# A fused attention and feed-forward kernel: the eight batches written out on every engine instead of a loop with two batches per round

### What does this kernel compute?

```python
# attention, on the normalised x
q_hk = (hidden_q @ Wq.T).reshape(b, s, H, K)
q_big = einsum('bshk,hkq->bshq', q_hk, w_kc_q)
kv_rope = kv_c * cos + rotate_half(kv_c) * sin
q_r = einsum('bshq,hqr->bhsr', q_big, W_qr);  k_r = einsum('bld,hdr->bhlr', kv_rope, W_kr)
attn = softmax(einsum('bhsr,bhlr->bhsl', q_r, k_r))
ctx_c = einsum('bhsl,bld->bhsd', attn, kv_rope)
x = x + einsum('bhsd,hkd->bshk', ctx_c, w_kc_kv).reshape(b, s, H * K) @ Wo.T
# feed-forward, on the normalised x
thought = layer_norm(x)[:, -1, :] @ agg_w + agg_b
4 times: thought = thought + (gelu(layer_norm(thought) @ d1_w + d1_b) @ d2_w + d2_b)
x = x + layer_norm(xn + sigmoid(xn @ gate_w + gate_b) * (thought @ bc_w + bc_b))   # xn: the normalised x
```

### What was edited?

The loop goes: every engine's program is a plain sequence of eight bodies, with `n` a Python integer throughout. With it, all values of waits are constants, the slices by register become plain slices, and the tests `isinstance(n, int)` and `isinstance(g, int)` drop out of `first`, `last` and four conditions. Order, slots, buffers and amounts of the work stay as they were.

```diff
-        def batches(eng, batch):
-
-            batch(0, 0)
-            with eng.Fori(0, (B - 2) // 2) as i:
-                batch(i * 2 + 1, 1)
-                batch(i * 2 + 2, 0)
-            batch(B - 1, 1)
+        def batches(batch):
+
+            for n in range(B):
+                batch(n, n % 2)
 
         def first(n):
-            return isinstance(n, int) and n == 0
+            return n == 0
 
         def last(n):
-            return isinstance(n, int) and n == B - 1
+            return n == B - 1
...
-                if not (isinstance(g, int) and g < 4):
+                if not (g < 4):
                     sp.wait_ge(st_done, g * KT - 3 * KT)
...
-            batches(sp, batch)
+            batches(batch)
...
-                copy(xs[:, bass.ds(m * XB, XB)], u[:, :, :].rearrange("p s m -> p (s m)")).then_inc(x_saved, 1)
+                copy(xs[:, slice(m * XB, (m + 1) * XB)], u[:, :, :].rearrange("p s m -> p (s m)")).then_inc(x_saved, 1)
...
-                    mm = pe.matmul(ps_x[:, 0:S], mw[wi][:, mt, p * 128:(p + 1) * 128], xn_hl[xi][:, bass.ds(n * S + mt * B * S, S)],
+                    mm = pe.matmul(ps_x[:, 0:S], mw[wi][:, mt, p * 128:(p + 1) * 128], xn_hl[xi][:, slice(n * S + mt * B * S, n * S + mt * B * S + S)],
                                    start=(i == 0), stop=(i == len(SPLIT_MT) - 1))
...
-                if not (isinstance(g, int) and g == 0 and j < 3):
+                if not (g == 0 and j < 3):
```

More of the change, by code:

```diff
@@ L351, in batch @@
                             newton(n - 1, ROOT_SLOTS[p, t])
-            batches(pool, batch)
+            batches(batch)
             pool.wait_ge(pv_done, B * TB)
@@ L506, in normalise_u @@
                 for all_, one in ((rs_all, rs), (nm_all, nmu)):
-                    copy(all_[:, bass.ds(m * ST, ST)], one[:, :]).then_inc(kept, 1)
+                    copy(all_[:, slice(m * ST, (m + 1) * ST)], one[:, :]).then_inc(kept, 1)
                 act.wait_ge(x_saved, m + 1)
@@ L515, in gate @@
                 act.wait_ge(post, m * POST_OPS + 9)
-                act.activation(gates[:, bass.ds(m * XB, XB)], z[:, :, :].rearrange("p s m -> p (s m)"),
+                act.activation(gates[:, slice(m * XB, (m + 1) * XB)], z[:, :, :].rearrange("p s m -> p (s m)"),
                                ACT.Tanh, scale=0.5).then_inc(gate_out, 1)
-            batches(act, batch)
+            batches(batch)
             ctx_high(1, NP - 1, B * NP - 1)
@@ L792, in batch @@
                             p_kv(n, par, p, t - LAG)
-            batches(pe, batch)
+            batches(batch)
             g = B * NP - 1
@@ L940, in negate_max @@
                 dve.wait_ge(mx_read, g * MX_OPS + MX_OPS)
-                if not (isinstance(g, int) and g == 0):
+                if not (g == 0):
                     dve.wait_ge(mrow_done, g)
@@ L969, in post_a @@
                 o = m * POST_OPS
-                c = bass.ds(m * XB, XB)
+                c = slice(m * XB, (m + 1) * XB)
                 dve.wait_ge(proj_done, m * ST + ST)
@@ L1045, in batch @@
                                 post_c(n - 1, ps_x[:, :])
-            batches(dve, batch)
+            batches(batch)
             g = B * NP - 1
```

### What does the profiler show before the change?

How to read it: one execution, slowest core, us unless ns; L and a number is a source line. 1 busy time by engine, 2 the same in 40 slices (tenths; PEclk the granted TensorE clock), 3 DMA queues, 4 the chain that set the end, 5 groups by cost and what they waited for, 6 DMA issues and landing times.

```text
span 1165.6 us, 39347 instructions
## 1 busy us (share of the span) xinstructions
PE 1073.1 (92%) x14644; PEld 714.8 (61%) x14644; DVE 886.5 (76%) x1573; ACT 657.9 (56%) x1179; POOL 890.4 (76%) x956
## 2 busy tenths in 40 slices
PE   5799999999999997999999989999999999999361
PEld 4446666666666665666666655666666667667240
DVE  5488888788868885788868776778878786887448
ACT  1546666566656664566656654566656665666322
POOL 0349988798889975898879876898879886878713
PEclk9989999999999998999999998999999999999655
DMA  9120001000100010000100010000100020000002
GB/s 340 48 78 15 21 18 30 16 21 15 30 12 21 18 31 12 14 21 19 30 11 21 17 33 16 9 21 19 30 16 21 15 89 11 15 16 2 1 2 72
DMA packets 42567, 36.37 MB, mean 31 GB/s; under 512 B 7864, under 2 KB 39416, under 8 KB 41920
## 3 DMA queue, kind: packets, MB, share of 16 engines
q1 hardware_dynamic: 41792, 29.49, 8.6%
q10 hardware_dynamic: 576, 4.19, 1.0%
HBM read 17.27 MB, written 2.10 MB: 17 GB/s over the span
## 4 chain that ended last, share of the span: by engine, by line
PE 81%; DVE 8%; issue 4%; DMA 4%; SPq 2%; ACT 1%; POOL 1%; DVEq 0%; ACTq 0%; POOLq 0%
PE ps_s L742 14%; PE ps_s L741 14%; PE ps_m L614 13%; PE ps_o L660 8%; PE ps_o L663 8%; PE ps_o L670 8%; PE ps_x L602 3%; PE ps_x L686 3%; DMA qq<-q_lo 2%; DVE mx L936 2%; PE ps_x L625 2%; SPq L255 1%; PE ps_x L678 1%; PE ps_x L713 1%; DMA plo_all<-wqr_dram 1%
## 5 line engine op out<-in xcount | busy, mean ns | idle before, releaser
L210 POOL TENSOR_TENSOR plo_all<-big 128x512 f16<-128x512 f32 x640 | 689.5, 1096 | 187.7 <-ACT big L469 186.7
L936 DVE TENSOR_REDUCE mx<-ps_m 128x1 f32<-128x512 f32 (+1 forms) x832 | 544.0, 666 | 199.8 <-PE ps_m L614 167.5
L469 ACT ACTIVATE big<-ps_s 128x512 f32<-128x512 f32 x768 | 458.0, 597 | 357.8 <-PE ps_s L742 356.8
L741 PE MATMUL ps_s<-qq,k_hl 128*128 128x512 f16 (+1 forms) x832 | 317.3, 381 | 12.6 <-issue 12.6
L742 PE MATMUL ps_s<-qq,k_hx 96*128 96x512 f16 (+1 forms) x832 | 319.0, 383 | 0.0
L614 PE MATMUL ps_m<-k_hl,qq 128*128 128x512 f16 x768 | 293.8, 383 | 6.7 <-DMA qq<-q_lo 5.5
L660 PEld LDWEIGHTS ps_o<-k,big 128*128 128x128 bf16 x3072 | 186.4, 98 | 122.4 <-issue 2.8
L663 PE MATMUL ps_o<-k,big 128*128 128x64 f16 x3072 | 220.0, 193 | 0.0
L670 PE MATMUL ps_o<-k,plo_all 128*128 128x65 f16 x3072 | 218.8, 193 | 0.0
L660 PE MATMUL ps_o<-k,big 128*128 128x65 f16 x3072 | 218.1, 193 | 0.0
L210 DVE TENSOR_TENSOR plo_all<-big 128x512 f16<-128x512 f32 x128 | 172.4, 1347 | 0.0
(11 more groups left out here) (189 smaller groups left out, 914.8 us busy)
## 6 DMA issues: line engine op xcount, KB each, us to landing
qq<-q_hi SPq DMA_DIRECT2D x256, 32.0 KB, 1.9
qq<-q_lo SPq DMA_DIRECT2D x128, 32.0 KB, 1.9
tables<-kv_dram SPq DMA_DIRECT2D x8, 384.0 KB
big<-wq_dram ACTq DMA_DIRECT2D x1, 2048.0 KB, 14.9
xs<-x_dram SPq DMA_DIRECT2D x4, 512.0 KB, 17.5
big<-wo_t_dram SPq DMA_DIRECT2D x1, 2048.0 KB, 12.9
tables<-d_w_dram SPq DMA_DIRECT2D x2, 1024.0 KB, 6.8
out_dram<-big SPq DMA_DIRECT2D x8, 256.0 KB, 2.2
```

The costliest lines, as they stand in the source:

```text
L210: eng.tensor_tensor(probs_lo(t)[0:r, :], probs(t)[0:r, :], probs_hi(t)[0:r, :], ALU.subtract).then_inc(done, 1)
L469: act.activation(probs(t)[0:r, :], ps_s[0:r, (p * KT + t) % 2, :], ACT.Exp, scale=1.0 / SC).then_inc(p_done, 1)
L741: pe.matmul(ps_s[0:r, j % 2, :], k_hl[par][:, c], qq[p % 4][:, 0, :], start=True, stop=False)
L936: dve.tensor_reduce(o, i, AX.X, ALU.max).then_inc(mx_read, 1)
```

### How fast was the old version?

| | |
|---|---|
| median of 3 runs | 1167.55 us (1167.28 to 1168.71) |
| the profiled execution | 1167.4 us |
| its span, first to last instruction | 1165.6 us |
| mean granted TensorE clock | 0.957 |
| DVE busy | 886.5 us (76%) |
| ACT busy | 657.9 us (56%) |
| POOL busy | 890.4 us (76%) |
| instructions in the profile | 39347 |

### What did the forecast say?

The prediction took PE, busy 92% of the span, as the bound. Two loop returns' 12.60 us idle, 4.86 slower matmuls and 1.53 a stretch later, other terms 0, took 1167.4 to 1148.4 us, range 1145.5 to 1152.0.

### Did it help?

New time over old: 0.9852, so faster.

The change made the kernel faster, and its median lies 1.1 us above the forecast. The median of four runs is 1149.54 us (1148.02 to 1151.74), before it is 1167.41 us (1164.47 to 1168.71, four runs); the ratio is 0.9852, with a 95% interval of 0.9827 to 0.9877. A second measurement, of five runs beside fifteen of the kernel before, gave 1149.45 against 1167.86 us and 0.9843 (0.9825 to 0.9861). The forecast was 1148.4 us with a range of 1145.5 to 1152.0, so both medians lie inside it.

The account below looks back on a forecast made before the run.

Parts of the forecast that it names:

- What bounds: Whole span: PE, busy 92%, sets the pace; only taking away PE's work or idle time helps.
- The two returns, 18.99 us: Loop edges, batches 2 to 3 and 4 to 5: 12.60 us idle, 4.86 slower matmuls, 1.53 one stretch later, all saved.
- The step after a return, 1.53 us: One stretch behind each return: 0.77 and 0.76 us excess, 0.60 of each a wait for the queries' DMA, counted to the return.
- The other engines, 0: Returns on the engines besides PE: hidden under PE's gap and written out too; no other engine takes over.
- Constants, 0: Waits in the loop: register additions lie beside queued work, value 0, bounds 0.5 us loss to 2.4 us gain.
- More code, 0: PE's program of eight bodies instead of four: executed and fetched code about what it was, cost 0.
- rival (d): Straight code starves PE at edges between fetched blocks: slower, 1193.1 us with 13 stalls of 3.44 us; chance 0.03.
- The total, 1148.4: Whole execution: profiled 1167.4 us less 19.0 gives 1148.4 us.
- the other signs named for the profile after: PE slices third to 36th at 9, edge stretches 14.4 to 14.5 us, start and tail within 0.5 us, among others.
- (a): Starts of odd batches: the gap belongs to the place, not the return; 1167.2 us, no change; chance 0.03.
- (b): At the returns: the taken branch's 7.3 us go, but the second stall stays; 1160.1 us; chance 0.06.
- (c): Loop waits: register work was on the path, 19.6 us more gained; 1128.8 us; chance 0.03.

Follow-up runs that it names:

- one return: Kernel before, with batches 0 to 2 and 7 written out and a loop of two rounds for 3 to 6, plus 68 idle instructions on PE: 1158.75 us, ratio 0.9923.
- the short branches: Changed kernel plus a PE loop of two empty rounds at the starts of batches 3 and 5: 1150.78 us, ratio 0.9850 to the kernel before.
- the hint: Kernel before, its loop kept on every engine but given hint_back_edge=True: 1150.86 us, ratio 0.9865; measured again 1150.43 beside 1149.45 us for the changed kernel.
- the loop on PE alone: Kernel before, with the loop kept on PE and the other four engines written out: 1166.11 us, ratio 0.9992.
- 16 idle instructions: Kernel before, with 16 instructions that wait for nothing at PE's start, moving PE's loop head: 1158.34 us, ratio 0.9914.
- 128 and 208 idle instructions: Kernel before, with 128 or 208 instructions that wait for nothing at PE's start, moving PE's loop head: 1161.33 us (0.9944) and 1171.28 us (1.0032).
- the register kernel: Changed kernel's straight code, but batches 1 to 6 keep waits and slices on a register set by moves: 1151.66 us, ratio 0.9870 to the kernel before.

### Why was the prediction right?

**What bounds.** That only PE's idle and slow time counts held: DVE, ACT and POOL have the same busy time as before, and PE's waits take the whole change.

**The two returns, 18.99 us.** Measured 19.14 in the middle. Idle time was put at 12.60 in the gaps and 1.20 in the step behind them, 13.80 together; 14.04 went. The clock's part was put at 4.86, with 0.33 more of busy time in the step behind, 5.19 together; the busy time fell by 5.10. That the term was PE's return, and neither the loop form nor the registers, is shown by one return (about half), the short branches (nothing) and the hint (nearly nothing with two), and by the two fetches within each gap.

**The step after a return, 1.53 us,** was the weak term, and it came right in part by luck. I charged the waits for the queries' DMA to the returns. Over the middle, PE waits 1.6 us for this DMA before and 0.8 after, in other places; so 0.8 us of idle time went by this cause and not 1.2, and a wait for DVE of 0.9 us in five pieces, which I hadn't counted, is gone too. Whether a return brings these waits about isn't settled. A stretch that is over 0.25 us too long stands behind all seven returns of four profiles (the kernel before, the loop on PE alone, one return, 16 idle instructions), and behind three of the hinted kernel's four (two profiles; 0.54, 0.27 and 0.52 us), but behind none of the four with 128 and 208 idle instructions (14.40 and 14.41). At edges without such a return it stands 3 times in 76.

**The other engines, 0.** Right for the changed kernel, where they are written out too. Had only PE been changed, their returns would have cost 1.0 us each.

**Constants, 0.** Held in the one profile of the register kernel, by its middle; the median of its runs, 2 us higher, isn't explained.

**More code, 0, and rival (d).** Held, since no stall by issue turned up in PE's straight code. Two readings behind it were off: the 129 fetches are PE's alone and became 116, beside 70 of the other engines that became 42, so less is fetched and not about the same; and the stretch of 352.49 us is under three batches of some 124.4 us, not three and a half.

**The total, 1148.4 against 1149.88 of the profiled execution.** The 1.5 us are the start (0.83) and the tail (0.81), which I had said would stay within 0.5 us, less 0.15 by which the middle did better. Of the other signs named for the profile after, two failed by a little: the third slice of PE stands at 8, and the stretches at the edges reach 15.03 us instead of 14.5. In the start, PE's first matmul had to wait 13.0 us for weights instead of 12.7, and further transfers and copies came later too. In the tail, the last six matmuls of the projection ran at the lower clock, in 1.40 us instead of 0.83. Over the kernels here the first query matmul of batch 1 lies between 190.9 and 194.9 us where nothing but the loop was changed; this part isn't steady enough for 0.5.

**Rivals.** (a) is refuted by the changed kernel itself, whose same places have no gap. (b) didn't come about, but its observation was real: the two stalls are two loads, and one can be had without the other. (c) is refuted by the register kernel, whose profile shows clean stretches of 14.40 and 14.41 us with the register work in them, and none shorter. The Trainium skill, in "Advanced Engine Details and Errata", section Control Flow Timing, has 108 ns for a compare-and-branch. On PE the near ones here took 76 ns falling through and 214 and 237 ns taken, so this is the right size for them only within a factor of about two, and the page leaves out what a far one costs. The Trainium skill, in "Runtime: NRT & Kernel Launch", section Instruction fetch mechanics, says of taken branches that a target outside the loaded window has to be fetched before execution goes on. The trace agrees: a fetch of q8 stands inside each of PE's far branches without a hint, and these last 3375 to 4492 ns over all profiles here.

### What carries over to other kernels?

A loop whose first instructions have to be fetched again when it returns pays for each return: here, with 3507 matmuls and as many weight loads in a round, some 9.5 us on PE, of which 6.3 us are waiting for code and 2.4 us the clock behind it. Look at the records of the loop's own line and at the fetches of the instruction queues, compare equal stretches on both sides of the return, and either write the rounds out or give the loop a hint for its closing branch, which got 16 to 17 of the 18 us. If the loop must stay as it is, look for a second stall a few instructions behind the head, and move the head over the block's edge.

### What did the runs show of the hardware beyond that?

The record of a far branch isn't the same on all engines. PE's contains the fetch. ACT's record is 54 ns long, but its next step comes 3.3 us later, so the stall shows only as a hole; here the kernel before at its first return:

```profile
L215 ACTq COMPARE_BRANCH  x1: 54/54/54, 436.2 to 436.2; - x1
...
L215 ACTq FUSED_REGOPS  x1: 68/68/68, 439.5 to 439.5; - x1
```

Idle times of PE of 2.9 to 3.7 us were enough for the lower clock at five returns (16, 128 and 208 idle instructions), each with 1.8 to 3.1 us lost behind them. At the second return of the kernel with 208 a gap of 3.04 us left the clock at 1.00, so the length of the gap alone doesn't decide; the waits of 0.85 and 0.88 us never lowered it.

A single DVE operation can take nearly five times its usual time. In the execution of 1156.93 us one subtraction of L210 took 6982 ns where the median is 1435, at 640 us in straight code; PE waited 3.6 us for DVE, and the clock fell behind it:

```profile
L210 DVE TENSOR_TENSOR plo_all<-big x128: 678/1435/6982, 79.5 to 1064.3; 128x512 f16<-128x512 f32 x128
```

POOL makes operations of the same line at that time; why this one was slow stays open. The kernel's other four runs took 1149.38 to 1151.40 us.
